# A gated layer with product-key experts: the attention's output product between the scatter's second and third quarter

### What does this kernel compute?

```python
x = x + tanh(g_xattn[0]) * xattn(layernorm(x), ctx_512, Wq, Wkv_expand, Wout)
x = x + tanh(g_ffn[0]) * ffn(layernorm(x), ...)
# xattn, at its end:
    attn = softmax(where(causal, scores, min))
    out = einsum('bhqk,bhkd->bhqd', attn, vh)
    return out.reshape(b, sq, H) @ Wout.T             # the output product
# ffn, at its end: 64 chosen experts of 2048 for each token
    z = silu(einsum('btd,bthkd->bthk', h, down_embed[indices]) * softmax(sc))
    return einsum('bthk,bthkd->btd', z, up_embed[indices])
```

### What was edited?

In the turns that have both a tile A and a tile Ct, `output()` moves from behind `scatter(3)` to behind `scatter(1)`. No instruction is added or taken away. In the turns without Ct the order stays.

```diff
                 if Ct:
                     scatter(0)
                     scatter(1)
-                    scatter(2)
-                if Ct:
-                    scatter(3)
                 if A and (Ct or not Fw):
                     output()
+                if Ct:
+                    scatter(2)
+                    scatter(3)
                 if A and not Fw:
                     for n in DE:
                         transpose_weights(n)
                 if A and B:
                     slots_T()
```

### What did one profiled run look like?

One profiled execution on the slowest core, in us unless ns is written; L12 is line 12 of the kernel. 1 busy time (PEld: TensorE's weight loads), 2 busy tenths in 40 slices (PEclk: granted clock), 3 DMA queues, 4 the chain that ended last, 5 costly groups with the idle time before them and its releaser, 6 DMA issues.

```text
span 1152.9 us, 48103 instructions
## 1 busy us (share of the span) xinstructions
PE 1110.2 (96%) x19196; PEld 997.2 (86%) x19196; DVE 992.9 (86%) x4244; ACT 756.0 (66%) x2582; POOL 331.0 (29%) x151
## 2 busy tenths in 40 slices
PE   6887999999999999999999999999999999999878
PEld 4777989898988899998989898989989888999867
DVE  3589988889888988988889988899898889998884
ACT  4774776666876666777666677666677766667411
POOL 4132133323223323223322322332322332321220
PEclk9998999999999999999999999999999999999989
DMA  9153665664466564456466456556545657544682
GB/s 210 36 134 97 160 160 101 147 154 119 124 160 127 121 160 126 126 145 160 96 152 149 123 125 160 130 118 159 132 124 141 160 89 158 147 123 119 154 191 46
DMA packets 304949, 154.54 MB, mean 134 GB/s; under 512 B 282735, under 2 KB 295895, under 8 KB 296535
## 3 DMA queue, kind: packets, MB, share of 16 engines
q1 hardware_dynamic: 304727, 151.47, 54.8%
HBM read 79.62 MB, written 4.72 MB: 73 GB/s over the span
## 4 chain that ended last, share of the span: by engine, by line
PE 89%; DVE 4%; DMA 2%; issue 2%; SPq 1%; ACT 1%; POOL 0%; DVEq 0%
PE bank L1393 19%; PE bank L1115 13%; PE bank L1094 13%; PE bank L1128 9%; PE bank L1161 9%; PE bank L1250 5%; PE bank L1169 3%; PE bank L1229 3%; PE bank L1213 3%; PE bank L1149 2%; PE bank L1187 2%; PE bank L1240 2%; PE bank L1264 2%; PE bank L1226 1%; PE bank L1268 1%
## 5 line engine op out<-in xcount | busy, mean ns | idle before, releaser
L1393 PE MATMUL bank<-ue,coef 128*128 128x256 f32 x1024 | 233.2, 382 | 1.4 <-ACT coef L449 1.4
L1393 PEld LDWEIGHTS bank<-ue,coef 128*128 128x128 f32 x1024 | 191.2, 192 | 25.4 <-ACT coef L449 1.6
L376 POOL TENSOR_TENSOR zll<-zl 128x2048 bf16<-128x2048 f32 x32 | 115.3, 3602 | 246.1 <-DVE r_h L846 246.0
L386 POOL TENSOR_TENSOR rstd<-veps,minus_half 128x1 f32<-128x1 f32 x32 | 66.1, 2067 | 411.8 <-DVE veps L868 411.8
L1094 PEld LDWEIGHTS bank<-z,hot_rT 128*128 128x128 bf16 x1984 | 150.2, 96 | 23.3 <-issue 22.3
L1115 PEld LDWEIGHTS bank<-uc,hot_r 128*128 128x128 bf16 x5952 | 152.7, 96 | 13.8 <-issue 10.1
L1115 PE MATMUL bank<-uc,hot_r 128*128 128x32 bf16 x5952 | 155.8, 177 | 8.6 <-issue 7.8
L487 ACT ACTIVATE P<-bank,smax 128x64 f32<-128x64 f32 x512 | 152.3, 350 | 8.5 <-DVE smax L737 4.7
L1094 PE MATMUL bank<-z,hot_rT 128*128 128x32 bf16 x1984 | 156.5, 177 | 0.8 <-DVE picked L709 0.8
L1094 PE MATMUL bank<-zll,hot_rT 128*128 128x32 bf16 x1984 | 155.6, 176 | 0.3 <-issue 0.3
L1094 PE MATMUL bank<-zl,hot_rT 128*128 128x32 bf16 x1984 | 155.6, 176 | 0.0
(11 more groups left out here) (162 smaller groups left out, 2164.8 us busy)
## 6 DMA issues: line engine op xcount, KB each, us to landing
hot_rT<-expert_rows SPq DMA_DIRECT2D x62, 1024.0 KB, 6.2
xt<-in_x SPq DMA_DIRECT2D x32, 128.0 KB, 2.5
out<-x1k SPq DMA_DIRECT2D x32, 128.0 KB, 2.1
ct<-in_ctx SPq DMA_DIRECT2D x32, 64.0 KB, 2.2
ue<-in_L_ffn_up_embed SPq DMA_DIRECT2D x1, 2048.0 KB, 13.7
z<-in_L_ffn_W_up SPq DMA_DIRECT2D x1, 1024.0 KB, 8.2
expert_rows<-r_h SPq DMA_DIRECT2D x64, 8.0 KB, 1.8
WupT<-expert_rows SPq DMA_DIRECT2D x1, 1024.0 KB, 4.7
```

The costliest lines, as they stand in the source:

```text
L376: nc.gpsimd.tensor_tensor(zll[:, zs, :, :], zl[:, zs, :, :], top_half(zl[:, zs, :, :]), ALU.subtract).then_inc(S["zll_ok"], 1)
L386: nc.gpsimd.tensor_tensor(rstd[:, :], veps[:, :], minus_half[:, :], ALU.pow).then_inc(S["rstd_ok"], 1)
L1393: last = mm(bG0[:, 0:DM], coef[:, c, :, :].rearrange("r h q -> r (h q)"), ue[:, c, :], start=(c == 0), stop=(c == C - 1))
```

### How long did it take before?

| | |
|---|---|
| time, median of 3 runs | 1160.2 us (1156.79 to 1160.84) |
| profiled execution, its own time | 1154.66 us |
| its span | 1152.9 us |
| PE busy | 1110.2 us (96%) |
| DVE busy | 992.9 us (86%) |
| ACT busy | 756.0 us (66%) |
| POOL busy | 331.0 us (29%) |
| chain that ended last, PE's share | 89% |

### What happened to the run time?

The kernel now needs 1.5% more time.

After the change the kernel takes 1175.18 us (median of 4, 1172.64 to 1178.59), in the same comparison 1158.49 before: ratio 1.015, interval 1.0117 to 1.0183. It is slower by 16.7 us.

What follows compares the result with a forecast made beforehand. TensorE, busy 35.96 of 36.00 us in a middle turn, was taken to bound the kernel. 28 turns at 0.7 (19.6 us) and 3.2 in the first make 23 us: 1160.2 + 23 is about 1183 us, range 1173 to 1189.

Steps and rivals of the forecast that it cites:

- The copy's wait costs 0.7 us a turn: Ahead of the up-embedding product: it starts at about 454.0 in place of 453.31; 28 turns at 0.7 give 19.6 us.
- The 0.1 that the forecast had for the hand-over: Between the end of ScalarE's fourth-quarter copy (453.87) and the up-embedding product's start (about 454.0): about 0.1 us.
- VectorE having the output product earlier buys nothing: VectorE gets the output product 2.4 us earlier, but its line 880 began without waiting for it: no gain.
- The scatter's 192 matmuls follow each other without idle time, so nothing is gained there: TensorE's scatter in a middle turn: no idle time for the output product, moved behind quarter two, to fill; no gain.
- The rival: Between scatter quarters: hidden waits about as large as the new one get filled, time stays 1160 us; within half a per cent 0.06.
- The first turn with both tiles: Half the scatter (2.5 us) and the copy come behind TensorE's 4.33 us wait for the output's input: some 3.2 us lost.

### Why was the prediction right in direction and high in size?

The main cause: in each turn of the pipeline the product with `up_embed` needs ScalarE's copy of the fourth quarter of the scatter (192 one-hot matmuls on TensorE), and the output product had filled that wait. With it in the middle of the scatter the copy lies bare, and an undisturbed turn takes 34.62 us in place of 33.89, 0.73 us in each of 28 turns, 20.4 us. The kernel went from 1158.49 to 1175.18 us, 16.7 more, where 23 were forecast. Shown by four runs: with half of the product put back behind the scatter a turn took 34.18 us and the kernel 1159.67; with the product done in both places a turn cost just its extra 0.95 us of work, 34.84; with the product behind the third quarter the time was that of the middle, 1175.76; and with the order of the change kept but the last copy cut from 0.60 to 0.39 us, a turn took 34.46 and the kernel 1168.45, where the change takes 1175.18.

Point by point:

- *The copy's wait costs 0.7 us a turn.* Right: 0.73. The product starts 0.84 us behind the scatter's end where it was 1.16 with useful work in it, and its first weight load comes in the open (0.10). The 0.1 that the forecast had for the hand-over from the copy to the product stood on no row: the hand-over took 0.05 us, and the open weight load, which the forecast didn't have, made up for it.
- *VectorE having the output product earlier buys nothing.* Right: VectorE's next step on it started 6.51 us behind the scatter's start, before 6.44, and in neither of the two turns read did it wait for the product.
- *The scatter's 192 matmuls follow each other without idle time, so nothing is gained there.* This step failed. It was read from one turn that ran clean. In 14 of 28 turns before, TensorE stood still inside the run or at its end, for up to 0.80 us, together 5.5 us. Broken in two by the product, the run has such a stall in one of 28 turns, of 1.0 us. So part of the cost came back, some 4.4 us in these two traces, a term that the sum put at nothing. The profile's total for the line could not have shown it: of the 7.8 us of idle time called "issue" on TensorE's scatter line before, 5.2 lie in the last turns, which the change doesn't touch, and after the change the total is 9.4.
- *The rival: small waits for the copies between the quarters, hidden in TensorE's records, which the product in the middle would fill.* It didn't come in the middle turns: a clean scatter takes 4.80 us in one run before and twice 2.40 after, and with the product done in both places a turn was longer by the extra work alone.
- *The first turn with both tiles (one in the attention, one at its end) loses 3.2 us, half a scatter and the copy behind the wait for the attention's result.* The mechanism was there (the idle time grew from 4.33 to 7.29 us), but the term was mis-sized: from the scatter's start to TensorE's transposes inside the product with `up_embed` the turn took 20.45 us in place of 19.15, 1.3 more. The reason is in the granted clock, below.
- With the measured terms the sum is 20.4 + 1.3 - 5.8 + 3.8 = 19.7 us, against 16.7 in the medians and a forecast of 23. The 5.8 is what the 28 turns before take beyond 33.89 us each. The 3.8 is what two turns of the trace after take beyond 34.62: some 2.0 of stalls and 1.6 of a stretch at half clock behind one of them. That trace is of the slowest of four executions, whose times span 6 us, so the 3.8 need not be in the others. The time fell near the lower end of the range, 1173 to 1189. The stalls, which the forecast didn't have, and the clock in the first turn both pull that way.

What makes TensorE stand still inside a run of small matmuls stays open, but the traces point one way. The stalls go with the length of the unbroken run: 192 matmuls stalled in 14 of 28 turns, 144 in 8 (3.3 us in all), and with a piece of work in the middle (runs of 96) the four kernels that have one stalled in 1 to 4 of 28 turns, 0.1 to 1.6 us in all. And they follow the transfers of instructions. The profile has an instruction queue with 153 packets, 16.4 KB each, and in the kernel with the product in both places, which has 232 TensorE instructions more, 154:

```profile
q8 instruction: 153, 2.51, 0.9%
```

```profile
q8 instruction: 154, 2.52, 0.9%
```

In the 28 turns of the six traces the scatters hold 27 stalls of more than 0.05 us. Each ends 1.25 to 1.54 us behind the end of a packet of this queue, where in each trace only 10 to 12% of the scatter's matmuls start 1.2 to 1.6 us behind one. The stalls of 0.95 and 3.80 us in the trace after, one outside the scatter and one in the last turns, end 1.47 and 1.41 us behind one. Most packets go with no stall: of some 134 in the 28 turns before, 13 stand ahead of one in the scatter. So refills of TensorE's instructions that come late are the likely cause. It is not shown, as no run changed the refills and nothing else.

The Trainium skill, "Runtime: NRT & Kernel Launch", section "Instruction fetch mechanics", says that instructions come in 16 KiB blocks while earlier ones run and that the cost is mostly hidden. The packet size here agrees, and so do the many packets without a stall.

### What carries over to other kernels?

A short piece of work between a producer's last part and its consumer can be the cover of the copy between them. Before moving it, measure from the end of the last part to the consumer's first instruction (here 0.84 us once the piece is gone) and see what else fills it: leaving half of the piece there kept nearly the whole benefit. And read a long run of small instructions over many turns, not in one: half of the turns here held a stall that the turn chosen for reading didn't.

### What did the runs show of the hardware that was not expected?

At half clock the one-hot matmuls hardly slow down. In all six traces the scatter's matmuls start every 27 ns at a granted clock of 0.50 and every 25 at 1.00 (medians); those of the product with `up_embed`, in the four traces that have some at 0.50, every 427 and 216. Windows of the first turn that has both a tile in the attention and a tile at its end, before (stretch, length, PE busy, granted clock, DMA share, GB/s): output product and transposes, then two pieces of the product with `up_embed`:

```profile
107.50:109.80 2.30, 2.30 (x7) 0.50 0.96 321
109.80:111.50 1.70, 1.70 (x5) 0.50 1.02 414
111.50:113.20 1.70, 1.70 (x5) 0.50 0.87 366
```

And after: output product, half of the scatter, then the product with `up_embed`:

```profile
106.28:108.15 1.87, 1.87 (x4) 0.50 1.01 412
108.15:110.76 2.61, 2.61 (x98) 0.50 0.90 377
...
111.61:116.89 5.28, 5.28 (x24) 1.00 0.00 0
```

After TensorE's idle time, 4.33 us before and 7.29 after, the granted clock is 0.50, 1.2 GHz, in both. Before, the slow stretch fell on the output product and on f32 matmuls of `up_embed`, whose first 24 took 7.00 us to the next line where a middle turn has 5.18. After, it fell on the output product and half of the scatter, and half a scatter took 2.61 us where it takes 2.40 at full clock, while the product with `up_embed` ran at full clock in 5.28. So a slow stretch costs by what stands in it: 1.8 us with the f32 product, 0.2 with 96 one-hot matmuls of 32 columns, and this is most of the difference between the 3.2 us forecast for that turn and the 1.3 measured.
